# Operand stacks of the last two attentions: built by 0/1 matrix products on chip instead of a store and a re-read

### What does this kernel compute?

```python
# x after three sub-layers: (8, 256, 128); 16 heads, head width 8; value width 64 (L1_attn), 8 (L1_xattn)
def _L1_attn_ref(representations, Wc, bc, Wo, bo):
    cp = jax.nn.leaky_relu(jnp.einsum('btd,cd->btc', representations, Wc) + bc)
    q = cp[..., :ATT_DIM].reshape(B, T, H, dh)
    k = cp[..., ATT_DIM:2 * ATT_DIM].reshape(B, T, H, dh)
    v = cp[..., 2 * ATT_DIM:].reshape(B, T, H, dv)
    scores = jnp.einsum('bqhd,bkhd->bhqk', q, k) / SCALE
    attn = jax.nn.softmax(scores, axis=-1)
    out = jnp.einsum('bhqk,bkhd->bqhd', attn, v).reshape(B, T, V_DIM)
    proj = jax.nn.leaky_relu(jnp.einsum('btv,dv->btd', out, Wo) + bo)
    return representations + proj
...
# L1_xattn: Q from x, K and V from ctx_1024, causal mask, softmax, out @ Wo.T + bo
# L1_ffn:   h = bitlinear(x, w_fc) + gate * (x @ v.T @ fast_b.T @ u.T)
#           r = max(h, 0); bitlinear(r * r, w_proj)      (bitlinear: ternary weights times a row scale)
x = _layernorm(x + _L1_attn_ref(...), axis=-1)
x = _layernorm(x + _L1_xattn_ref(...), axis=-1)
x = _layernorm(x + _L1_ffn_ref(...), axis=-1)
```

### What does the change do?

- New class `Stacks`: 0/1 matrices `pick` are built once at the start of stage `d` (GpSimd the one for Q, VectorE the one for K). For each pair of head slots, six bf16 products of TensorE with `pick` put the three parts into their rows in a bank of `A`, and one ScalarE copy takes 105 x 512 elements to `qst` or `kst`. Stage `d` has eight such steps, stage `e` four (its K stack from the context is still stored and re-read). For K the copy adds a column that makes the row of ones. Maxima and steps alternate on TensorE; group g needs the steps of g only.
- The maxima go to the 49th row in two halves: those of the first six of eight units early, the rest while the first scores by key are made.
- V of stage `d`: two of its four products stay ahead, two move behind the maxima; the `outer` product, the context's K and V, and the turned ternary weight move from ahead of the scores by key into the loop over g; the ternary work of VectorE moves from ahead of the maxima to behind them, in both stages.

The diff, cut to its core:

```diff
+class Stacks:
+
+
+    ROWS = HALF + STACK + 1
...
+        self.pick = sc.sb("pick", [P, 2, PARTS, PAIRS, P], BF16)
+        self.ones = sc.sb("ones", [P, 1])
+        self.cleared, self.picks, self.ones_done = ([sc.sem(f"{n}{t}") for t in "qk"] for n in ("clear", "pick", "ones"))
+
+    def build(self, eng, t):
+
+        self.held.wait(eng, "shared")
+        eng.memset(self.pick[:, t], 0.0).then_inc(self.cleared[t], 1)
+        eng.wait_ge(self.cleared[t], 1)
+        one = self.held["identb"][:, :].rearrange("p (f d i) -> p i f d", f=2, d=HD)
+        for at, n, part in BLOCKS:
+            for slot in range(at, at + n):
+                dst = self.pick[:, t, slot - at if t else part].rearrange("p i (f x) -> p i f x", f=2)
+                eng.tensor_copy(dst[:, :, :, slot * HD:slot * HD + HD], one).then_inc(self.picks[t], 1)
...
+    def stack(self, pe, t, parts, g, bank):
+
+        for c in range(2):
+            for part in range(PARTS):
+                mm = pe.matmul(bank[0:self.ROWS, c * S:(c + 1) * S], self.pick[:, t, part, 2 * g + c, 0:self.ROWS],
+                               parts(t, part), start=c == 0 and part == 0, stop=c == 1 and part == PARTS - 1,
+                               skip_group_check=True)
+        return mm
+
+    def keep(self, act, t, dst, g, bank):
+
+        at, src = dst[0:self.ROWS, 2 * g:2 * g + 2, :], bank[0:self.ROWS, 0:512].rearrange("p (c n) -> p c n", c=2)
+        if t:
+            return act.activation(at, src, ACT.Identity, bias=self.ones[0:self.ROWS, 0:1])
+        return act.activation(at, src, ACT.Copy)
...
@@ attention @@
+        v_banks = [O[:].rearrange("p c n -> p (c n)"), A[:, 0, :], Zc[:, :], A[:, 0, :]]
+        V_ORDER = (0, 2, 1, 3)
+        SPREAD = [A[:, 1, :], A[:, 0, :]]
+        STACK_OF = [(n % NZ, n // NZ) for n in range(STEPS)]
...
-                    ones_rows(sp, w, kst, stack_in)
                     context.load(sp)
-                sp.wait_ge(parts_done, 1)
-                sp.dma_start(dram.rearrange("t c p n -> p (t c) n"), parts[:].rearrange("p t c n -> p (t c) n"))\
-                    .then_inc(parts_out, 16)
-                sp.wait_ge(parts_out, 16)
-                load_stack(sp, dram[0], qst, "q", stack_in)
-                if wide:
-                    load_stack(sp, dram[1], kst, "k", stack_in)
-
-                sp.wait_ge(nm_done, 1)
-                for half in range(2):
-                    row = HALF * half + STACK
-                    sp.dma_start(qst[row:row + 1], nmT[PAIRS * half:PAIRS * half + PAIRS, :]).then_inc(mrow, 16)
+
+                for n, (p0, p1) in enumerate(((0, E_HEADS), (E_HEADS, PAIRS))):
+                    sp.wait_ge(nm_done, n + 1)
+                    for half in range(2):
+                        row = HALF * half + STACK
+                        sp.dma_start(qst[row:row + 1, p0:p1, :], nmT[n][(p1 - p0) * half:(p1 - p0) * (half + 1), :])\
+                            .then_inc(mrow, 16)
...
                 if wide:
+                    stacks.build(pool, 0)
                     context.clear(pool)
...
@@ ScalarE @@
                 if wide:
-                    ffn.keep_low_rank(act, A[:, 0, :])
-                act.wait_ge(row_full, 1)
-                act.activation(nmT[:, :], A[0:H, 1, 0:S], ACT.Copy, scale=-1.0).then_inc(nm_done, 1)
-                ffn.keep_turned(act, 0 if wide else 1, A[:, 0, :])
-                if wide:
-                    context.keep(act, A[:, 1, :])
+                    ffn.keep_low_rank(act, Zc[:, :])
+                    act.wait_ge(stacks.ones_done[0], 1)
+                for n, (t, g) in enumerate(STACK_OF):
+                    act.wait_ge(stack_full, n + 1)
+                    stacks.keep(act, t, (qst, kst)[t], g, A[:, n % 2, :]).then_inc(stack_kept, 1)
+
+                def keep_rows(n):
+                    act.wait_ge(row_full, n + 1)
+                    act.activation(nmT[n][:, :], A[0:nmT[n].shape[0], 1, 0:S], ACT.Copy, scale=-1.0).then_inc(nm_done, 1)
 
                 def exps(g):
                     for kt in range(TT):
@@ -1698,10 +1756,16 @@
                     act.wait_ge(pv_done, g + 1)
                     act.activation(Os[:, g], O[:, :, 0:S], ACT.Copy).then_inc(kept, 1)
 
+                keep_rows(0)
                 exps(0)
+                keep_rows(1)
                 for g in range(NG):
                     if g + 1 < NG:
                         exps(g + 1)
+                    if wide and g == 2:
+                        context.keep(act, A[:, 1, 0:S])
+                    if g == 3:
+                        ffn.keep_turned(act, 0 if wide else 1, A[:, 0, :])
                     keep(g)
                 if not wide:
                     act.wait_ge(turned, 1)
...
@@ VectorE @@
@@ -1709,35 +1773,43 @@
 
             @block.vector
             def _(dve):
+                if wide:
+                    stacks.build(dve, 1)
+                    stacks.build_ones(dve)
                 held.wait(dve, tag)
                 ch = Chain(dve, chain)
                 dve.wait_ge(z_done, NZ)
                 if wide:
                     ch.link(dve.scalar_tensor_tensor(zl[:], z[:], 0.01, z[:], ALU.mult, ALU.max))
                 split_parts(dve, ch.link, zl[:], rest[:], lambda c: parts[:, :, c, :], parts_done)
-                for n in range(NV):
-
+
+                def value(nth):
+
+                    n = V_ORDER[nth]
                     tt, cols = n // 2, slice(512 * (n % 2), 512 * (n % 2) + 512)
-                    dve.wait_ge(v_full, n + 1)
+                    dve.wait_ge(v_full, nth + 1)
                     dve.tensor_tensor(zv[:, tt, cols], v_banks[n], held["d_bv"][:, cols], ALU.add).then_inc(v_read, 1)
-                    dve.wait_ge(v_read, n + 1)
+                    dve.wait_ge(v_read, nth + 1)
                     dve.scalar_tensor_tensor(V[:, tt].rearrange("p h v -> p (h v)")[:, cols], zv[:, tt, cols], 0.01,
                                              zv[:, tt, cols], ALU.mult, ALU.max).then_inc(v_done, 1)
-                if wide:
-                    ffn.ternary(dve, 0, A[:, 0, :])
-                else:
-                    ffn.ternary(dve, 1)
+
                 for u in range(UNITS):
 
                     g, qt = u // TT, u % TT
                     keys = n_keys(qt)
                     dve.wait_ge(max_full, u + 1)
                     src = Sc[:, u % 2, :].rearrange("p (f x) -> p f x", f=2)[:, :, 0:2 * keys]
-                    dst = mx[:, qt, :].rearrange("p (f h) -> p f h", f=2)[:, :, 2 * g:2 * g + 2]
+                    late = u // EARLY
+                    dst = mx[late][:, qt, :, 2 * (g - late * EARLY // TT):2 * (g - late * EARLY // TT) + 2]
                     dve.tensor_reduce(dst, src.rearrange("p f (c k) -> p f c k", c=2), AX.X, ALU.max)\
                         .then_inc(max_done, 1)
+                    if wide and u in (1, 3):
+                        value(u // 2)
                 if wide:
-                    context.split(dve, A[:, 0, :])
+                    value(2)
+                    value(3)
+                    ffn.ternary(dve, 0, A[:, 0, :])
+                    context.split(dve, A[:, 1, S:2 * S])
 
                     dve.wait_ge(pv_done, NG)
...
@@ TensorE @@
                 mm.then_inc(x_turned, 1)
+                if wide:
+                    ffn.inner(pe, Zc[:, :])
                 pe.wait_ge(xT_done, 1)
                 pe.matmul(Sc[:, 0, 0:S], wq[:, :], xT[:, :], start=True, stop=True).then_inc(z_full, 1)
                 if wide:
                     pe.matmul(Sc[:, 0, 512:512 + S], held["d_wk"][:, :], xT[:, :], start=True, stop=True)\
                         .then_inc(z_full, 1)
-                for n in range(NV):
+
+                def value(nth):
+
+                    n = V_ORDER[nth]
                     tt, cols = n // 2, slice(512 * (n % 2), 512 * (n % 2) + 512)
                     pe.matmul(v_banks[n], xT[:, tt * P:(tt + 1) * P], held["d_wv"][:, cols], start=True, stop=True)\
                         .then_inc(v_full, 1)
+
+                def stack(n):
+
+                    t, g = STACK_OF[n]
+                    if n >= 2:
+                        pe.wait_ge(stack_kept, n - 1)
+                    stacks.stack(pe, t, lambda t, part: parts[:, t, part, :], g, A[:, n % 2, :]).then_inc(stack_full, 1)
+
                 if wide:
-                    ffn.low_rank(pe, A[:, 0, :])
-                    pe.wait_ge(stack_in, 2 * STACK_IN + ONES_IN)
-                    pe.wait_ge(v_done, NV)
-                else:
-                    pe.wait_ge(stack_in, STACK_IN)
+                    value(0)
+                    pe.wait_ge(ffn.bv_done, 1)
+                    value(1)
+                for t in range(NZ):
+                    stacks.wait_picks(pe, t)
+                pe.wait_ge(parts_done, 1)
+                stack(0)
+                stack(1)
+                if not wide:
                     pe.wait_ge(context.stack_in, STACK_IN + ONES_IN)
 
```

(99 more changed lines are left out.)

### Where does the old version spend its time?

One profiled execution on the slowest core, in us unless ns is written; L12 is line 12 of the kernel. 1 busy time (PEld: TensorE's weight loads), 2 busy tenths in 40 slices (PEclk: granted clock), 3 DMA queues, 4 the chain that ended last, 5 costly groups with the idle time before them and its releaser, 6 DMA issues. The chain is left out here.

```text
span 566.2 us, 9824 instructions; the slowest of 8 cores (561.7 to 566.2 us)
## 1 busy us (share of the span) xinstructions
PE 398.0 (70%) x3339; PEld 238.9 (42%) x3339; DVE 359.6 (64%) x1095; ACT 242.5 (43%) x475; POOL 196.0 (35%) x236
## 2 busy tenths in 40 slices
PE   4505565448497999999995998999896148714753
PEld 2303343224143444444442887787683014501222
DVE  0305788888988878888833399989843861355122
ACT  0146564545474677877673344434330005100320
POOL 3175674664323122201001299888801000010000
PEclk9756676666679999999998899999897757965587
DMA  6266544543520322133000631111100201000000
GB/s 169 69 201 204 175 139 127 153 142 115 191 81 3 94 54 80 58 94 96 1 3 1 199 93 38 39 57 39 57 29 10 78 6 44 1 15 28 1 1 9
DMA packets 39088, 42.38 MB, mean 75 GB/s; under 512 B 4212, under 2 KB 32102, under 8 KB 38656
## 3 DMA queue, kind: packets, MB, share of 16 engines
q1 hardware_dynamic: 38240, 39.50, 24.3%
q10 hardware_dynamic: 800, 2.26, 1.1%
HBM read 34.39 MB, written 7.28 MB: 74 GB/s over the span
## 5 line engine op out<-in xcount | busy, mean ns | idle before, releaser
L1152 DVE CUSTOM_DVE_ANT_0 m_masked_out<-m_ring,m_maskq 128x256 bf16<-128x256 f32 x256 | 92.3, 420 | 13.8 <-PE m_ring L1301 12.8
L1045 ACT ACTIVATE m_E<-m_Sc 128x1024 f32<-128x1024 f32 x64 | 62.3, 1023 | 19.0 <-PE m_Sc L1331 19.0
L425 PE MATMUL c_L<-held_c_phi,c_xT 128*128 128x128 f32 x512 | 62.3, 275 | 0.7 <-ACT c_xT L301 0.7
L425 PEld LDWEIGHTS c_L<-held_c_phi,c_xT 128*128 128x128 f32 x512 | 61.0, 192 | 3.4 <-ACT c_xT L301 0.9
L322 ACT ACTIVATE c_E<-c_L 128x1024 f32<-128x1024 f32 x32 | 32.8, 1025 | 50.2 <-PE c_L L434 48.2
L359 DVE TENSOR_REDUCE c_M<-c_L 128x128 bf16<-128x1024 f32 x32 | 38.7, 1209 | 15.0 <-PE c_L L425 15.0
L990 ACT ACTIVATE m_W<-m_W,m_bs 128x128 f32<-128x128 f32 (+1 forms) x128 | 46.7, 449 | 1.7 <-POOL m_W L908 1.7
L284 POOL TENSOR_TENSOR c_half_sum<-c_E 128x512 f32<-128x512 f32 x32 | 40.7, 1272 | 15.6 <-ACT c_E L322 13.9
L1331 PE MATMUL m_Sc<-m_maskk,held_identb 128*128 128x512 bf16 x128 | 39.6, 392 | 0.0
L908 POOL TENSOR_TENSOR m_W<-m_W,m_future 128x1024 f32<-128x1024 f32 x16 | 37.6, 2353 | 5.0 <-DMA m_W<-gates_g_dram 5.0
L1301 PE MATMUL m_ring<-m_bk,m_bq 48*128 48x256 bf16 x256 | 27.1, 291 | 12.0 <-DVE mh_r L1108 4.9
(11 more groups left out here) (299 smaller groups left out, 813.2 us busy)
## 6 DMA issues: line engine op xcount, KB each, us to landing
m_W<-gates_g_dram SPq DMA_DIRECT2D x8, 1024.0 KB, 7.6
m_b_parts<-m_bparts SPq DMA_DIRECT2D x16, 256.0 KB, 3.7
c_We<-in_c_W SPq DMA_DIRECT2D x16, 256.0 KB, 2.7
m_bq<-m_b_parts SPq DMA_DIRECT2D x32, 96.0 KB
m_bk<-m_b_parts SPq DMA_DIRECT2D x32, 96.0 KB
m_a_parts<-m_aparts SPq DMA_DIRECT2D x32, 64.0 KB
m_aq<-m_a_parts SPq DMA_DIRECT2D x32, 48.0 KB
m_ak<-m_a_parts SPq DMA_DIRECT2D x32, 48.0 KB
```

The costliest lines, as they stand in the source:

```text
L425: mm = pe.matmul(L[:, u % RING, b, :], xT[:, b, tt * P:(tt + 1) * P], phi[:, c * P:(c + 1) * P], start=b % 4 == 0, stop=True, skip_group_c ...
L1045: act.activation(E[:, (2 * g + kt) % 4, :, :], Sc[:, i, :].rearrange("p (j q) -> p j q", j=GJ), ACT.Exp, scale=SCALE).then_inc(pair_free[i ...
L1152: ins = dve.tensor_tensor_reduce(masked_out[:, i, c, :], src[:, c * S:c * S + S], maskq[:, qt, :], 1.0, -BIG, ALU.add, ALU.max, accum_out= ...
```

### How fast was the old version?

| | |
|---|---|
| median of three runs | 569.95 us |
| the profiled execution, own time | 568.04 us |
| its span, slowest core | 566.2 us |
| spans of the eight cores | 561.7 to 566.2 us |
| mean granted clock of TensorE, by core | 0.817 to 0.825 |

### What was predicted before the run?

The last two attentions were taken to be bound by a wait on the store and re-read, not an engine. Gains of 5 + 5 - 1.3, nearly 9 us off 569.95, gave 561.3 us, range 556.5 to 568.0.

### What happened to the run time?

Run time went down by 3.0%.

The changed kernel takes 0.970 of the time before, 95% interval 0.9653 to 0.9747. On the 570.41 us measured for the kernel before, that is 17 us less (14 to 20). I had forecast 561.3 us, 9 us less.

What follows compares the result with a forecast made beforehand.

Steps and rivals of the forecast that it cites:

- this wait: Last two attentions: parts ready at 438.8 and 505.0 us, first scores only at 455.3 and 515.4.
- TensorE's new work: Stack steps in both attentions: about 1.6 us each at the low clock, 0.8 at full clock, copy about 0.6.
- the second attention's maxima: Stage e: start near 507.3, four steps interleaved, TensorE sets the pace, end near 520.5 instead of 526, 5 us sooner.
- the turned weight and the second transposes: Stage e, loop over g: these cost about 1.5 us.
- the halved maxima: Both attentions: part of the maxima's DMA is hidden, about 1 us saved in each.
- the build: Start of stage d: building the 0/1 matrices falls into VectorE's idle start, may delay z by half a microsecond.
- the maxima ended 9.4 us sooner: Stage d: the eight maxima end near 456 to 458 instead of 465, some 8 us sooner.
- the work moved into the loop: Stage d, loop over g: V products, outer product, context projections and turned weight give back about 4 us.
- The lengthening by 8 us: Slower case: moved work lengthens the loop by 8 us, late ternary weight holding its last group.
- the case for a slower kernel: TensorE stays at low clock, twelve steps in series at 1.6 us, loop 8 us longer: 573 us; chance slower 0.05.
- The end of the kernel: End of the kernel: the added scope costs a barrier, perhaps 0.8 us.

### Why the prediction had the direction and the cause, but half the size

I had forecast 561.3 us, some 9 us less than before; the changed kernel took 17 us less.

**The main cause is that the Q and K stacks no longer travel through DRAM.** With that trip put back alone, everything else left as changed, the kernel took 573.39 to 574.87 us, 0.8% more than before the change, where the changed kernel takes 3.0% less. In the two attentions that is 121.5 us against 99.6, with 118.4 before the change: the stacks made on chip are worth 22 us, and the rest of the change by itself costs 3. The prediction named this wait as the bound, and rightly: before the change TensorE idled 13.48 us for it in the first of the two attentions and 12.62 in the second. The re-reads of the second attention in the kernel before, core 1 (shortest, median and longest issue in ns, then first and last start):

```profile
L1402 SPq DMA_DIRECT2D e_qst<-e_parts_dram x6: 493/629/722, 507.1 to 510.5; - x6
```

The store alone took 2.1 us from the parts being ready (504.97) to the first re-read (507.1), and the last of six re-reads, issued at 510.5, held the scores until 515.4. The Trainium skill ("DMA: Bandwidth & Descriptors", "Anatomy of one DMA") puts a fixed cost of about 2.0 us on a transfer issued by GpSimd, most of it the confirmation that the last byte has landed; the 2.1 us of this store, issued by SyncE and with its data, are near it.

**The step that failed: TensorE's new work was priced at the low clock that the kernel before had shown.** I took the second attention's maxima to be bound by TensorE, 14 us of work, ending 15.5 us after the parts. They ended 12.7 us after them: on core 5 the granted clock went from 0.50 to 0.93 while the new steps (six 0/1 products and a copy each) and the maxima ran without a gap, six products took 0.82 us in place of 1.48, and VectorE's reduces then set the pace (6.23 us busy in those 8). That is 2.8 us of the miss. Ahead of this phase stood a wait before the change: with it, the maxima ran at 0.50 on every core, both in the kernel before and with the trip put back alone; with the wait filled by useless products they ran at 0.58 to 0.92, by core. The Trainium skill ("TensorE: Matmul & The Clock Gate", "What's actually happening") says that activity is what releases the half rate; these runs agree, with 0.82 us against 1.48 for the same products.

**The loop behind the maxima was charged in series, where TensorE had idle time.** I charged 1.5 us to the second attention's loop for the turned weight and the second transposes. From the first scores by key to the last output it took 11.8 us before and 11.2 after, 0.7 less: 2.2 us of the miss. Core 1 of the kernel before, then core 5 of the changed one (busy time of TensorE first, granted clock sixth):

```profile
529.73:541.54 11.81, 10.84 (x112) 3.88 (x112) 0.00 (x0) 6.99 (x11) 0.00 (x0) 0.70 0.01 1
515.52:527.32 11.80, 11.76 (x118) 4.58 (x118) 4.01 (x6) 7.82 (x13) 0.00 (x0) 0.70 0.01 2
```

At the same clock of 0.70 the loop is as long as before: TensorE's busy time grew by 0.9 us, and its idle time fell from 1.0 us to nothing. On the six cores with a clock of 0.76 it took 11.1 to 11.2 us; no run isolates what the clock gave there. With the halved maxima, expected at 1 us and measured at 1.4, the second attention gave 10.4 us, where I had said 5.

**The first attention has two speeds.** I said 4 to 6 us, less half a microsecond for the build. Three cores at 0.50 in the steps gained 4.8 to 6.4 us, counted against the median before; the four at 1.00 gained 9, since the maxima then follow VectorE's pace and end 4 us sooner. The median core gained 8.4. Its terms: the maxima ended 9.4 us sooner, where 8 less 0.5 was said; the halved maxima gave 2.7 us, where 1 was said; the work moved into the loop cost 3.5 us, where 4 was said. In all 4.5 us were said, and 3.9 us of the miss lie here. That the slower cores come near the forecast is luck: on two of them the maxima gained only 6.0 us, the halved maxima 2.7, and the loop cost only 2.3. One reading behind the 4 us was wrong: the 23 us with TensorE busy for 19.29 were not the loop over g alone, but held the transposes and the products that the change moves into it. The loop itself was 18.0 us with TensorE busy for 15.85, so it had 2.2 us of idle time. The lengthening by 8 us, which the case for a slower kernel rested on, did not come: it was 2.3 to 3.9 us.

**Smaller terms.** A step of six products took 1.37 us at the low clock and 0.73 at the full one, where I had said 1.6 and 0.8; the copy took 0.60 us for Q, as expected, and 0.69 for K. The parts came 1.1 us later (said: 0.5 for the build), of which 0.4 are the build on VectorE. The end of the kernel lost 1.2 us (said: 0.8), and the last sub-layer 0.3 (said: nothing). So the miss of 8.6 us, 17.3 against 8.7, adds up as 2.8 + 2.2 + 0.4 in the second attention and 3.9 in the first, less 0.7 at the end.

**The halved maxima and the moved work are parts of the gain only beside the main one.** With the maxima sent in one piece the two attentions took 4.1 us more on a core like for like. With the ternary work put back ahead of the second attention's maxima, that stage took 3.5 us more. With the trip in place all these moves together lost 3 us, because the trip had hidden the moved work for nothing.

**The clock alone is not the main cause.** With TensorE kept busy by useless products during the trip in the kernel before, its clock stood at 0.99 to 1.00 when the second attention's scores began, and the maxima then ran at 0.58 to 0.92, by core. The two attentions took 118.0 us in place of 118.4, and even the core with 0.92 gained only 1.3 us in that stage. In the first attention there was nothing to gain: VectorE was busy 9.14 us of the 9.8 that its maxima took. What the clock adds to the removed trip is larger, up to 4 us in the first attention's maxima, but no run holds it at one level in the whole changed kernel.

### What carries over to other kernels?

A wait of 10 us or more on a store and its re-read can be worth replacing by TensorE and ScalarE work even when nothing hides that work. What ran in the shadow of the wait must then be moved, and the move pays only together with the removal. Before charging added work in series, look for the engine's idle time in the loop that takes it. When a change fills TensorE's idle time, price the work in and behind it at both levels of the clock, and give each stage two outcomes instead of one: here they lay 4 us apart.

### What did the runs show of the hardware that was not expected?

- In one execution of one program, cores with the same code ran the next phase at either level: the last reduce of the first attention ended 23.3 us after the start of the stage on four cores and 27.3 on three. The cores that had finished their V products early, and so idled 2.8 to 2.9 us ahead of the steps, ran the first of these steps (the new 0/1 products) at the low clock; those that had run V slower and idled 1.6 to 1.7 us ran them at the full one. Two cores of two other executions idled 2.9 us and still had the full clock, so the idle time alone does not decide it. The slowest core sets the metric, so the mean over cores hides this.
- How long a raised clock outlasts the change from dense to sparse products differs by core: with useless products put into the second attention's wait in the kernel before, all cores stood at 0.99 to 1.00 through that wait, and the maxima behind it ran at a mean of 0.58 on one core and 0.92 on another.
- Work placed on VectorE goes with a lower TensorE clock. With 6 us of it ahead of the second attention's maxima, TensorE waited about 2.1 us for VectorE among them, and six of eight cores, at 0.63 to 0.76, ended the maxima 1.8 to 2.3 us later than the best of the eight, at 0.95, in the same code.
